# A transformer block with 4-bit weights on eight cores: scale rows copied within SBUF, small inputs loaded first, and attention done in four groups of heads

### What is the reference?

```python
def _dequant(qw, qz, sc, g_idx):
    # W[i,j] = sc[g[i],j] * (wq[i,j] - (zq[g[i],j] + 1)), eight 4-bit values per word
    ...
    return sc[g_idx] * (wq - zq[g_idx])

def _L0_ffn_ref(x, ...):                       # hidden 512, inner 1376, 4 groups, 10 down groups
    w_gu = _dequant(qweight_gu, qzeros_gu, scales_gu, g_idx_gu)
    inter = jnp.einsum('bsh,hf->bsf', x, w_gu)
    h = jax.nn.silu(inter[..., :1376]) * inter[..., 1376:]
    return jnp.einsum('bsf,fh->bsh', h, _dequant(qweight_down, qzeros_down, scales_down, g_idx_down))

def _L0_attn_ref(hidden_states, Wqkv, Wo):     # 32 heads of 16, one key and value head for all
    qkv = hidden_states @ Wqkv
    scores = jnp.einsum('bqhd,bkd->bhqk', q, k) * scale
    scores = jnp.where(causal[None, None], scores + alibi[None], NEG_INF)
    probs = jax.nn.softmax(scores, axis=-1)
    attn = jnp.einsum('bhqk,bkd->bqhd', probs, v).reshape(B, S, H)
    return attn @ Wo

x = x + 0.5 * _L0_ffn_ref(_layernorm(x), ...)  # x is (4, 256, 512)
x = x + _L0_attn_ref(_layernorm(x), Wqkv, Wo)
x = x + 0.5 * _L0_ffn_ref(_layernorm(x), ...)
```

### What was edited?

The diff changes the beginning and the attention.

In the beginning the scales and zeros come in as 88 rows of 128 columns, as the first load of SyncE's queue. The split parts are copied by five DMAs from SBUF straight to their rows, without DRAM, and the input `head` is gone. The small inputs of the down weights are loaded from ScalarE's queue, all down selectors are transposed and copied before the first tile, and the down scales' high part is copied there too. The next chunk of words is loaded before the zeros' rows are written. VectorE normalises the tokens before it unpacks the first words. Tile 0 no longer runs gate and then up, but both together for each operand part, in the order in which the parts come; the group sums come after them.

In attention the query projection comes before the key's, and three calls of `stay_warm` inside that stretch and the one before the output projection are gone. Scores are taken for four groups of eight heads, each of three banks; the maxima are transposed after groups 0 and 1 and after groups 2 and 3. The exponentials follow in the same order. The sums for values and denominators are made for each group in matmuls of 128 and 64 columns in place of 256 columns, and each group is normalised and projected by itself. The output weights come in four loads in place of sixteen.

```diff
-        num_banks, den_banks = (bank[6], bank[0]), (bank[7], bank[1])
-        y_bank = bank[2]
+        s2_banks, pv_banks = bank[4:7], (bank[7], bank[0])
+        y_bank = bank[1]
...
+            g, i = divmod(c, 3)
+            return (0, CH * g, 4) if i == 2 else (1, CH * g + 2 * i, 2)
...
+        def chunk2(e):
+
+            g, i = divmod(e, 3)
+            return ((0, 0), (1, 0), (1, 1))[i] + (CH * g,)
+
+        def slot(g, i):
+            return 3 * (g % 3) + i
...
+            def spread_rows(row, a, done):
+
+                dst = sz3_sp[row:row + G_GU, :, :].rearrange("g u (j n) -> g (u j) n", n=CW)
+                sp_.dma_start(dst.bitcast(F32), parts[:, a, :].bitcast(F32)).then_inc(done, 16)
+
+            sp_.dma_start(bulk[:, :], t["bulk"]).then_inc(bulk_in, 16)
             for n in range(2):
...
-            sp_.dma_start(zdw[:, :], bass.AP(qz_d.tensor, 0, [[D // 64, 8 * G_D], [1, D // 64]])).then_inc(zdw_in, 16)
-            sp_.wait_ge(sd_zero, 1)
-            for n in range(2):
-                sp_.dma_start(sd_raw[PART * n:PART * n + G_D, :], sc_d).then_inc(sd_in, 16)
-
+            sp_.wait_ge(sz_zero, 1)
+            sp_.wait_ge(s_hi, 1)
+            spread_rows(2 * PART, 0, s_ok)
             sp_.wait_ge(s_ready, 1)
+            spread_rows(2 * PART + G_GU, 1, s_ok)
+            sp_.wait_ge(sz_hi, 1)
+            spread_rows(0, 2, sz_ok)
             sp_.wait_ge(sz_ready, 1)
-            for a, b in ((0, 80), (80, CR)):
-                sp_.dma_start(bass.AP(split_dram.tensor, a * CW, [[CW, b - a], [G_GU * 2 * F, 4], [1, CW]]),
-                              parts[a:b, :, :].bitcast(F32)).then_inc(s_out, 16)
+            spread_rows(G_GU, 3, sz_ok)
+            spread_rows(PART, 2, sz_ok)
+            load_raw(1)
             sp_.wait_ge(zd_ok, 1)
             sp_.dma_start(bass.AP(z_rows_dram.tensor, 0, [[D // 8, 8 * G_D], [1, D // 8]]), zdi[:, :]).then_inc(zd_out, 16)
-            load_raw(1)
-            sp_.wait_ge(s_out, 32)
-            sp_.wait_ge(sz_zero, 1)
-            sp_.dma_start(sp[:, :, P:F].bitcast(F32),
-                          bass.AP(split_dram.tensor, P, [[2 * F, 2 * G_GU], [F, 2], [1, F - P]])).then_inc(s_ok, 16)
-            sp_.dma_start(sz3[0:2 * G_GU, :, :].rearrange("r g n -> r (g n)").bitcast(F32),
-                          split_dram[2:4].rearrange("a g n -> (a g) n")).then_inc(sz_ok, 16)
-            sp_.dma_start(sz3[PART:ZROWS, :, :].rearrange("r g n -> r (g n)").bitcast(F32), split_dram[2]).then_inc(sz_ok, 16)
...
+            dma(zdw[:, :], bass.AP(qz_d.tensor, 0, [[D // 64, 8 * G_D], [1, D // 64]]), zdw_in)
+            act.wait_ge(sd_zero, 1)
+            for n in range(2):
+                dma(sd_raw[PART * n:PART * n + G_D, :], sc_d, sd_in)
...
+            act.wait_ge(sd_in, 32)
+            nc.scalar.copy(sd_p[:, :], sd_raw[:, :]).then_inc(sd_hi, 1)
             act.wait_ge(sel_d_t, 1)
             nc.scalar.copy(sel_d[:, 0:4 * P], scale_d_ps[0:FULL, :]).then_inc(sel_d_ok, 1)
+            act.wait_ge(sel_d_t, 2)
+            nc.scalar.copy(sel_d[:, 4 * P:8 * P], scale_ps[2][0:FULL, :]).then_inc(sel_d_ok, 1)
             root(1)
+            act.wait_ge(sel_d_t, 3)
+            nc.scalar.copy(sel_d[:, 8 * P:F], gate_ps[0:FULL, 0:F - 8 * P]).then_inc(sel_d_ok, 1)
...
-            act.wait_ge(gu_w, 1)
-            nc.scalar.copy(weights(0, 0), product(0)).then_inc(gu_hi, 1)
             xt_high(0)
             xt_high(1)
-            act.wait_ge(gu_w, 2)
-            nc.scalar.copy(weights(0, 1), product(1)).then_inc(gu_hi, 1)
-            for n in range(2):
-                act.wait_ge(sel_d_t, n + 2)
-                c = slice(4 * P * (n + 1), min(4 * P * (n + 2), F))
-                nc.scalar.copy(sel_d[:, c], acc[n][0:FULL, 0:c.stop - c.start]).then_inc(sel_d_ok, 1)
+            for u in range(2):
+                act.wait_ge(gu_w, u + 1)
+                nc.scalar.copy(weights(0, u), product(u)).then_inc(gu_hi, 1)
             nc.scalar.activation(warm[:, 2:3], warm[:, 0:1], ACT.Silu)
-            act.wait_ge(sd_in, 32)
-            nc.scalar.copy(sd_p[:, :], sd_raw[:, :]).then_inc(sd_hi, 1)
...
+            def exps(e):
+                g, i = divmod(e, 3)
+                act.wait_ge(s2_ok, e + 1)
+                if e == 9:
+                    act.wait_ge(pv_ok, 1)
+                nc.scalar.activation(pt[:, slot(g, i), :], s2_banks[e % 3][:, :], ACT.Exp).then_inc(exp_ok, 1)
...
+            maxima_by_row(0)
             act.wait_ge(delta_in, 16)
-            for c in range(CH):
-                for u in range(CH * c, CH * (c + 1)):
-                    ins = nc.scalar.activation(qp[R_MAX:R_QK, 0, u, :, :].rearrange("p h q -> p (h q)"), mt_bank[R_MAX:R_QK, 0:P],
-                                               ACT.Copy, scale=delta[PART:2 * PART, u:u + 1])
-                ins.then_inc(m_act, 1)
-
-            for e, (s, kt, u) in enumerate(CHUNKS2):
-                act.wait_ge(s2_ok, e + 1)
-                if e == 0:
-
-                    act.wait_ge(values_ok, 1)
-                    act.wait_ge(sel_done, 8)
-                if e == 2 * CH:
-                    act.wait_ge(pv_ok, 1)
-                nc.scalar.activation(pt[e // CH % 2][:, e % CH, :], s2_bank(e)[:, :], ACT.Exp).then_inc(exp_ok, 1)
+            low_max_rows(0)
+            act.wait_ge(values_ok, 1)
+            act.wait_ge(sel_done, 8)
+            exps(0)
+            exps(1)
+            low_max_rows(1)
+            exps(2)
+            maxima_by_row(1)
+            exps(3)
+            low_max_rows(2)
+            exps(4)
+            exps(5)
+            low_max_rows(3)
+            for e in range(6, 12):
+                exps(e)
...
-            unpack_words(0)
-            gu_scale(0)
             for _ in newton:
                 pass
             xn_tile(0)
             xn_tile(1)
+            unpack_words(0)
+            gu_scale(0)
             gu_scale(1)
-            nc.vector.tensor_tensor(onehot[:, :, :], codes.unsqueeze(1).to_broadcast([P, KT, ZROWS]),
-                                    gcl[:, 0:KT].unsqueeze(2).to_broadcast([P, KT, ZROWS]), ALU.is_equal).then_inc(hot_ok, 1)
             xt_low(0)
             xt_low(1)
             gu_low(0)
             gu_low(1)
...
+            def normalise(g):
+
+                src = pv_banks[g % 2][:, 0:4 * Q].rearrange("p (n s q) -> p n s q", n=2, s=2)
+                dve.wait_ge(pv_ok, g + 1)
+                nc.vector.reciprocal(rden[:, g, :, :], src[:, 1]).then_inc(rd_ok, 1)
+                dve.wait_ge(rd_ok, g + 1)
+                nc.vector.tensor_tensor(attn[:, g, :, :], src[:, 0], rden[:, g, :, :], ALU.mult).then_inc(n_ok, 1)
...
-                    pe.wait_ge(head_ok, 1)
+                    pe.wait_ge(s_ok, 32)
...
+            def first_gate_up(a, b, half):
+
+                for g in range(2):
+                    for k in (2 * half, 2 * half + 1):
+                        nc.tensor.matmul((gate_ps, up_ps)[g][:, 0:S], w_gu[:, 0, a, k, g, :], xt[:, b, k, :],
+                                         start=((a, b, k) == (0, 0, 0)), stop=False)
...
             down_selectors(0)
-            stay_warm(2)
+            down_selectors(1)
+            pe.wait_ge(sel_ok, 1)
+            down_selectors(2)
             for u in range(2):
                 spread_scales(u)
-            stay_warm(8)
+            stay_warm(4)
+            spread_scales(2)
             transposes(0)
             transposes(1)
             stay_warm(2)
-            spread_scales(2)
-            stay_warm(2)
+            pe.wait_ge(xt_hi, 2)
+            pe.wait_ge(sel_d_ok, 3)
+            for half in range(2):
+                pe.wait_ge(gu_hi, half + 1)
+                first_gate_up(0, 0, half)
+            pe.wait_ge(xt_lo, 2)
+            for half in range(2):
+                first_gate_up(0, 1, half)
+            spread_scales(3)
+            for half in range(2):
+                pe.wait_ge(gu_lo, half + 1)
+                first_gate_up(1, 0, half)
+            group_sums()
...
-            stay_warm(4)
...
+            def times_values(g, kt):
+
+                pe.wait_ge(exp_ok, 3 * g + 2 + kt)
+                if g >= 2 and kt == 0:
+                    pe.wait_ge(n_ok, g - 1)
+                for n, w in enumerate((vp[:, kt], vones)):
+                    out = pv_banks[g % 2][:, 2 * Q * n:2 * Q * (n + 1)].rearrange("p (s q) -> p s q", s=2)
+                    for h in range(2):
+                        for i in range(CH):
+                            at_ = slice((2 * i + h) * Q, (2 * i + h + 1) * Q)
+                            src, dst = slice(slot(g, 0), slot(g, 2)), slice(0, 2)
+                            if kt == 1:
+                                src, dst = slice(slot(g, 2), slot(g, 2) + 1), slice(1, 2)
+                            ins = nc.tensor.matmul(out[PART * i:PART * (i + 1), dst], w[:, h, :], pt[:, src, at_],
```

(160 more changed lines are left out.)

250 lines of the change are left out of this document (105 added, 145 removed).

### What does the profiler show before the change?

One profiled execution on the slowest core, in us unless ns is written; L12 is line 12 of the kernel. 1 busy time (PEld: TensorE's weight loads), 2 busy tenths in 40 slices (PEclk: granted clock), 3 DMA queues, 4 the chain that ended last, 5 costly groups with the idle time before them and its releaser, 6 DMA issues.

```text
span 156.3 us, 2488 instructions; the slowest of 8 cores (154.3 to 156.3 us)
## 1 busy us (share of the span) xinstructions
PE 144.6 (93%) x922; PEld 113.5 (73%) x922; DVE 97.0 (62%) x200; ACT 60.9 (39%) x129; POOL 51.4 (33%) x60
## 2 busy tenths in 40 slices
PE   6499977987999999999999999998999989999993
PEld 2254867975999998999885579874354448889992
DVE  6696829599997999997437522198454581112312
ACT  2343283325543525555351302979782010112110
POOL 8010037399875947665494530000000000000000
PEclk9999996599999999999999999999999999999999
DMA  4525999537744432730624420000000000000001
GB/s 105 118 50 122 182 211 196 146 37 136 146 128 101 131 67 67 138 119 2 169 116 113 122 59 0 0 4 0 0 4 0 0 0 0 0 4 0 0 0 67
DMA packets 6789, 11.18 MB, mean 72 GB/s; under 512 B 1374, under 2 KB 2974, under 8 KB 6762
## 3 DMA queue, kind: packets, MB, share of 16 engines
q1 hardware_dynamic: 5498, 8.04, 20.0%
q0 software_dynamic: 864, 2.82, 9.9%
q10 hardware_dynamic: 416, 0.17, 0.6%
HBM read 10.57 MB, written 0.53 MB: 71 GB/s over the span
## 4 chain that ended last, share of the span: by engine, by line
PE 72%; DVE 12%; DMA 6%; ACT 3%; issue 3%; SPq 1%; ACTq 1%; DVEq 0%
PE bank L1084 19%; PE bank L1352 10%; PE bank L1100 9%; PE bank L1109 5%; PE bank L1378 5%; DVE nm L936 4%; PE bank L1270 4%; DMA head<-head 3%; PE bank L1047 3%; DMA sz_sp<-scale_parts 2%; PE bank L1183 2%; PE bank L1319 2%; PE bank L1262 2%; PE bank L1202 1%; PE bank L1090 1%
## 5 line engine op out<-in xcount | busy, mean ns | idle before, releaser
L1084 PE MATMUL bank<-xt,w_gu 128*128 128x256 f32 (+1 forms) x264 | 37.5, 295 | 0.0
L1084 PEld LDWEIGHTS bank<-xt,w_gu 128*128 128x128 f32 (+1 forms) x264 | 36.2, 201 | 0.8
L1109 PE MATMUL bank<-idle_b 128*128 128x512 bf16 x65 | 20.0, 448 | 1.3 <-POOL idle_b L431 1.3
L452 POOL TENSOR_TENSOR raw_d<-raw_d,zd 128x512 int32<-128x512 int32 (+1 forms) x11 | 14.7, 1332 | 13.5 <-issue 6.6
L1100 PE MATMUL bank<-w_d,hs 128*128 128x512 f32 (+1 forms) x66 | 16.8, 394 | 0.0
L1352 PE MATMUL bank<-w_gu,xt 128*128 128x512 f32 (+1 forms) x72 | 16.5, 377 | 0.2 <-ACT xt L649 0.2
L456 POOL TENSOR_TENSOR w_d<-wf,w_d 128x512 fp32r<-128x512 f32 (+1 forms) x11 | 14.3, 1298 | 1.8 <-ACT w_d L561 1.8
L1352 PEld LDWEIGHTS bank<-w_gu,xt 128*128 128x128 f32 x72 | 13.0, 188 | 2.4 <-ACT xt L649 0.5
L764 DVE TENSOR_TENSOR w_gu<-bank,w_gu 128x512 fp32r<-128x512 f32 (+1 forms) x22 | 14.0, 674 | 0.7
L758 DVE TENSOR_TENSOR bank<-raw,bank 128x512 f32<-128x512 uint8 (+1 forms) x22 | 14.1, 676 | 0.2
L1109 PEld LDWEIGHTS bank<-idle_b 128*128 128x128 bf16 x65 | 6.6, 110 | 10.3 <-issue 5.2
(11 more groups left out here) (159 smaller groups left out, 222.0 us busy)
## 6 DMA issues: line engine op xcount, KB each, us to landing
raw_d<-qw_d SPq DMA_DIRECT2D x10, 256.0 KB, 4.1
w_at<-w_qkv SPq DMA_DIRECT2D x1, 1088.0 KB, 7.2
w_out<-w_o SPq DMA_DIRECT2D x16, 64.0 KB, 2.6
x<-x SPq DMA_DIRECT2D x2, 256.0 KB, 4.5
raw<-qw_gu SPq DMA_DIRECT2D x2, 256.0 KB, 7.7
raw<-qw_gu SPq DMA_DIRECT2D x2, 240.0 KB, 8.7
raw<-qw_gu SPq DMA_DIRECT2D x2, 128.0 KB, 2.8
mask_f<-masks SPq DMA_DIRECT2D x1, 256.0 KB, 9.0
```

The costliest lines, as they stand in the source:

```text
L452: nc.gpsimd.tensor_tensor(q, q, zd[0:jw(j), j % NR, :], ALU.subtract).then_inc(d_q, 1)
L1084: nc.tensor.matmul(out, w_gu[:, j, a, k, g, 0:jw(j)], xt[:, b, k, :], start=(i == 0 and k == 0), stop=False)
L1109: nc.tensor.matmul(idle_bank[:, :], idle_b[:, 0:P], idle_b[:, :], start=True, stop=True)
```

### How fast was the old version?

| what | us |
|---|---|
| median of three runs (lowest, highest) | 158.32 (158.11, 159.88) |
| the profiled execution's own time | 158.13 |
| span on its slowest core | 156.3 |
| busy: TensorE, VectorE, ScalarE, GpSimd | 144.6, 97.0, 60.9, 51.4 |
| TensorE busy on `stay_warm` matmuls, 65 of them | 20.0 |
| busy in 4 to 24 us: TensorE, VectorE | 16.45, 13.81 |
| busy in 96 to 124 us: TensorE, VectorE, ScalarE | 26.98, 15.57, 17.96 |
| reciprocals of 128x256 (one) and 128x64 (four) after the last sums but one and the last | 1.8, 2.2 |

### What was expected?

The prediction took the chain of waits through the beginning and attention to bound the kernel, with the feed-forward tiles between and the second layer unchanged: 158.3 - 5 - 2 = 151.3 us, between 148.0 and 155.0.

### What happened to the run time?

Run time went down by 3.5%.

The kernel after took 153.53 us (median of four runs, 153.24 to 153.72); the kernel before, beside it on the same chip, 159.09 us (four runs). The ratio of after to before is 0.9652, with a 95% interval of 0.9578 to 0.9726: about 5.5 us, or 3.5%, faster. The predicted time was 151.3 us, between 148.0 and 155.0.

A forecast was written before the change was run, and what follows sets the result against it.

The forecast's parts named there:

- The beginning's 4 us of VectorE idle: Beginning: VectorE keeps its work but loses idle time for group sums, scale rows and a down unpack, about 4 us.
- One of these two delays probably goes: another 1 us: Beginning: either VectorE's idle time or tile 1's half-speed matmuls (2.76 us against 1.59) goes with fewer pauses, 1 us.
- the 5 us forecast for the beginning: Beginning: about 4 us of VectorE idle time removed and another 1 us from a delay that goes, about 5 us.
- Attention, 2 us predicted: Attention: sums and one projection run between exponentials, queries come about 2 us earlier, longer sums take back half; gain about 2 us.
- the sums: Attention: 256 shorter records in place of 96, about 0.04 us each, grow from about 5.4 to 10 us.
- The slower ending (161 us): Short matmuls cost 0.056 us, sums take 14.3 us, TensorE's clock falls, beginning's gain lost; about 161 us; over 1% slower: 0.04.

### Why the prediction missed a little, and which steps held

**The main cause.** The kernel became 5.1 us faster (153.53 us against 158.61 in the largest set of runs of the kernel before): 3.5 us from the beginning, since the beginning's part of the change alone took 155.09 us, and 1.6 us from attention, which shrank from 36.5 to 34.9 us on every core. The forecast was 7 us, 5 from the beginning and 2 from attention.

What the beginning gained hangs mostly on the order of tile 0's work on ScalarE and TensorE. Before, ScalarE ran the selector copies, a table load (1.28 us) and the copy of the down scales one after another; that copy released GpSimd's gather of the zero rows only at 22.4 to 24.9 us, and the first scaled down weights came at 29.0 to 31.9. After, the gathers start at 14 to 15.5 and the weights come at 26.3 to 29.7; the chain of waits ran through the gather on three of eight cores before and runs through it on none after.

Moving that one copy ahead in the kernel before gave 2.3 us by itself (156.36 us against 158.66, with an interval of 0.5 to 3.5), and 1.6 us on cores with a mean clock of 0.985 or more, which kept most of their clock. With the whole old order put back into the changed kernel (two selector copies and the copy of the down scales late, gate before up) it took 158.4 us, so the whole gain was gone; on cores that kept most of their clock the cost was 4.7 us, so it was for the most part work and waiting. The 4.9 us lost are more than the 3.5 that the beginning had gained, so this mix is no plain way back: the chain ran through the gather on seven cores. Putting the one copy back behind the table load in the changed kernel cost nothing (153.5 us, gathers from 18.6 to 20.1): with the selectors done early the end of ScalarE's queue comes early enough. So the reading that fits all three runs is that the length of that queue in tile 0 counts, not the place of one copy. The early selectors without the new order of gate and up were not run.

A late gather also cost more than the wait for it. Before, VectorE waited for the zeros 0.46 and 0.79 us on cores 3 and 4 and no wait is shown on the others. But its next unpack of down words, which has a median of 0.59 us on core 1, took 3.38 us there and on core 3, and 2.80 on core 5, while GpSimd had three instructions in a row (timeline of the kernel before, core 1):

```profile
29.56 0.95 POOL L464 DMA_INDIRECT zd<-down_zero_rows,gdi  x1 [0.27 <-POOL raw_d L452]
30.00 3.38 DVE L769 TENSOR_SCALAR raw_d<-raw_d,cp 128x512 int32<-128x512 int32 x1
...
30.53 1.30 POOL L452 TENSOR_TENSOR raw_d<-raw_d,zd 128x512 int32<-128x512 int32 x1
...
31.78 1.30 POOL L456 TENSOR_TENSOR w_d<-wf,w_d 128x512 fp32r<-128x512 f32 x1
```

With the whole old order put back this unpack took 3.34 to 3.39 us on all eight cores; in the kernel after, and with the one copy moved ahead in the kernel before, no single VectorE instruction from 18 to 46 us took more than 1.53 us. That GpSimd's work is what lengthens it is read from these times and was not tested by itself.

**The beginning's 4 us of VectorE idle: the size held, the way was only part of it.** The prediction counted what VectorE idled for group sums, scale rows and a down unpack. On cores that kept most of their clock the beginning's part alone gave 4.2 us (median spans 154.5 and 150.3), on the slowest core, which sets the time, 3.5. Over the eight cores the idle time before the group sums fell from 3.28 to 6.26 us to 1.16 to 2.96, and the second spread came at 11.4 to 13.1 us in place of 14.8 to 16.3, as said. But the prediction did not see the chain from ScalarE's copy over GpSimd's gather to the down weights; 2.3 of the 3.5 us could be had by that chain's one move. So that the size came near is in part luck. The scale rows themselves matter less: sent through DRAM again in the changed kernel they cost 1.7 us (155.2 us; 1.3 on cores that kept most of their clock). These pieces overlap and don't add.

The table load in this queue took 1.28 us in each trace. The Trainium skill, page "ScalarE activation tables: per-element evaluation and per-set limits", section "What a function is on this engine", puts two functions of different sets one such load, 1283 ns, apart; the traces agree with 1.28 us.

**"One of these two delays probably goes: another 1 us": this step failed.** It took tile 1's half-speed matmuls (2.76 us against 1.59) for a delay that fewer pauses would remove. But in the profiled executions five of eight cores ran tile 1 at half clock before and four after, and six of eight had some half-clock stretch in the first 40 us before and after. Behind the new pause four cores fell in tile 0 or just before it, where two cores had fallen before. The window of core 2, the slowest of the kernel after (columns: length, busy time and count of TensorE, weight loads, VectorE, ScalarE, GpSimd, then granted clock, DMA share, GB/s; core 4 had a granted clock of 1.00 in it):

```profile
4.00:24.00 20.00, 15.07 (x81) 10.78 (x80) 13.91 (x40) 9.60 (x20) 4.75 (x5) 0.83 0.79 198
```

Core 2 was at half clock (1.2 of 2.4 GHz) from about 11 to 18 us, in tile 0, behind a pause of 2.15 us in which TensorE waited for the scale rows, and again in tile 1, whose twelve matmuls took 2.22 and 2.43 us; core 6 kept its clock behind one nearly as long (timelines, first core 2, then core 6):

```profile
10.30 0.69 PE L1066 MATMUL bank<-sz_sp,sel_gu 8*128 8x256 f32 x4 [2.15 <-DMA sz_sp<-parts]
```

```profile
10.27 0.69 PE L1066 MATMUL bank<-sz_sp,sel_gu 8*128 8x256 f32 x4 [2.02 <-DMA sz_sp<-parts]
```

In this execution four of the five cores with a pause of 1.86 to 2.84 us there fell in tile 0 or before it, three of them on the die with the lower clock; on the other die core 5 fell behind 1.89 us and core 6 did not behind 2.02. Core 7, with 1.12 us, fell only in tile 1. In the kernel's four other executions, too, the slowest core had a mean clock of 0.965 to 0.978. Core 4 had no pause, since its selector matmuls ran slowly (eleven in 2.31 us, 1.34 on core 2) and were done only when the rows came; it kept its clock until tile 2. The slowest core sets the time, and in the executions compared it lay 2.6 us above the cores that kept most of their clock; before, 2.3. So nothing was won on the clock, and of the 5 us forecast for the beginning this 1 us is missing. Filling the pause with eight more idle matmuls gave 152.63 us: no core was at half clock between 8 and 20 us, all fell behind that.

The Trainium skill, page "TensorE: Matmul & The Clock Gate", section "HAM oscillation — how this bites in real kernels", tells of a kernel where a wait for a transfer let the clock fall, so that the next tile began at 1.2 GHz. The traces agree for core 2 (eight transposes behind the pause took 1.97 us, 1.09 at full clock), but not for core 6, whose transposes took 1.09 us behind its pause of 2.02.

**Attention, 2 us predicted, 1.6 measured; the mechanism held, two terms did not.** Queries came 1.9 us earlier (scores begin 9.45 us after the first transpose, 11.32 before), near the 2 us predicted. The work behind the last exponentials fell by 4.1 us, from 8.31 to 4.25. What was mis-sized is the sums: predicted to grow from 5.4 to 10 us at 0.04 us a record, they take 6.4, since 32 records of 128 columns take 1.01 us (0.032 each) and 32 of 64 columns 0.58 us (0.018 each). Yet the gain was not larger, for a reason that the prediction did not have: the stretch from the first scores to the last sums grew from 16.86 to 21.22 us, 4.4 us. The sums on the chain in it grew from 2.0 to 3.2 us and a projection of 0.86 us came in. The other 2.3 us fall to the rest of the stretch, where ScalarE's rows of maxima (4 in 1.28 us) and its exponentials now hold the chain in turn with TensorE, in place of the one run of maxima on VectorE (6.75 us). So work moved between the exponentials was hidden only in part; 1.9 + 4.1 - 4.4 = 1.6 us is left. That this comes near 2 us is luck in part, as the sums were put too high and the longer stretch was not counted. The attention part was not run alone: its 1.6 us are read from the traces and from the difference to the run of the beginning alone.

**The slower ending (161 us)** needed short matmuls at 0.056 us each and a clock that falls in attention. Neither came: the shorter records took less (0.032 and 0.018 us), and the granted clock from 96 to 124 us was 1.00 on the slowest core.

**What stays open.** Why one core loses its clock behind the pause and another does not (1.89 us with a fall and 2.02 us without, on one die in one execution; with the copy of the down scales put back, 1.34 us with a fall and 1.77 without); how the 2.3 us of the moved copy divide between the gather and the half microsecond that it takes off ScalarE's way to the group sums; and how the gain of tile 0's order divides between the early selectors and the joint order of gate and up.

### What carries over to other kernels?

Follow the queue of a helper engine, not only the idle time of the busy one: here one copy at the end of ScalarE's tile-0 queue released GpSimd, GpSimd the gather, and the gather VectorE. VectorE's idle time showed little of it (at most 0.79 us), while one of its instructions took 3.38 us beside a row of GpSimd's: look for instructions far above their median, too. Count no gain for a half-clock stretch because a pause before it goes; the slowest core's distance from its neighbours, kernel by kernel, shows whether it went or moved. And work put between another engine's steps is a full gain only where the chain of waits does not pass through the engine that does it.

### What did the runs show of the hardware?

- Matmul records of the sums (32-column weights; time on the chain divided by records) took 0.056 us at 256 columns, 0.032 at 128 and 0.018 at 64: down to 64 columns no lower limit was met, where one near 0.04 us had been expected.
- A pause of TensorE of about 2 us for a transfer was followed by 3.4 to 6.8 us at half clock on four of five cores and by none on the fifth, in one execution of one kernel (worked out from the granted clock in windows of 2 us); with the pause filled, every core was at half clock at some time between 20 and 32 us instead.
- A VectorE unpack of 128x512 with a median of 0.59 us took 3.38 us while GpSimd had a gather of 0.95 us and two operations of 1.30 us in a row, and ended 0.3 us behind them.
